# Four-layer graph network on one core: an iota moved, an elementwise product given to ScalarE, list decoding reordered, and semaphore clears put elsewhere

### Which function is being tuned?

```python
h = jnp.maximum(_layernorm(x), 0.0)   # ahead of each of the four blocks
# block 0: three relational convolutions, five edge types
sums = segment_sum(h[src], dst * R + edge_types).reshape(N_NODES, R, -1)
mean = sums / jnp.maximum(cnt, 1.0)
h = jnp.einsum('nrd,rde->ne', mean, W) + h @ root + bias
# block 1: sums both ways along the edges, two weights
# block 2: two mean convolutions
# block 3: a scan over the edges in order
def body(out, em):
    m, idx = em
    return (out.at[idx].set(mobius_add(out[idx], m)), None)
```

### What does the change do?

Six edits. The `count_to` iota moves from the end of GpSimd's program in the first stage to the other iotas near its start (and the counts of `made` follow). The `node` iota moves behind the identity's select. ScalarE makes the upper part of `h`, which VectorE made. VectorE makes the lower part, the additions of the root product and the decodings in a new order. The scale has a semaphore of its own. The overflow block no longer clears the semaphores of the stage ahead of it; the block behind it clears those of both.

```diff
--- before.py
+++ after.py
@@ -75,10 +75,10 @@
 
 
 @contextmanager
-def programs(nc):
-
-
-    if FINISHED:
+def programs(nc, clear=True):
+
+
+    if FINISHED and clear:
         nc.clear_and_free_semaphores(list(FINISHED))
         FINISHED.clear()
     with nc.Block() as block:
@@ -312,6 +312,7 @@
         all_first, shifted, decoded, lists_turned, codes_copied, lows_copied = (
             sem(n) for n in ("all_first", "shifted", "decoded", "lists_turned", "codes_copied", "lows_copied"))
         vec, dev, scaled, normed = sem("vec"), sem("dev"), sem("scaled"), sem("normed")
+        scale_set, upper_done, lower_done = sem("scale_set"), sem("upper_done"), sem("lower_done")
         turned, copied, rooted, added = sem("turned"), sem("copied"), sem("rooted"), sem("added")
         filled, keyed, key_out, sized, summed_w = sem("filled"), sem("keyed"), sem("key_out"), sem("sized"), sem("summed_w")
         w_turns, w_copied = sem("w_turns"), sem("w_copied")
@@ -347,11 +348,11 @@
             def _(pool):
                 pool.memset(ident[:, :], 0.0).then_inc(ident_made, 1)
                 pool.memset(ones[:, :], 1.0).then_inc(ident_made, 1)
-                pool.iota(node[:, :], [[P, T]], base=0, channel_multiplier=1,
-                          allow_small_or_imprecise_dtypes=True).then_inc(numbered, 1)
                 pool.wait_ge(ident_made, 2)
                 pool.affine_select(out=ident[:, :], in_=ident[:, :], compare_op=ALU.not_equal, fill=1.0,
                                    base=0, pattern=[[-1, P]], channel_multiplier=1).then_inc(ident_made, 1)
+                pool.iota(node[:, :], [[P, T]], base=0, channel_multiplier=1,
+                          allow_small_or_imprecise_dtypes=True).then_inc(numbered, 1)
                 pool.memset(x_sb[:, T - 1, :], 0.0).then_inc(cleared, 1)
                 pool.memset(zero_i[:, :], 0).then_inc(made, 1)
                 pool.memset(ident_h[:, :], 0.0).then_inc(made, 1)
@@ -363,7 +364,9 @@
                           allow_small_or_imprecise_dtypes=True).then_inc(made, 1)
                 pool.iota(record[:, :, 0], [[P, T]], base=0, channel_multiplier=1,
                           allow_small_or_imprecise_dtypes=True).then_inc(made, 1)
-                pool.wait_ge(made, 8)
+                pool.iota(m["count_to"][:, :, :], [[1, P], [0, RUN]], base=0, channel_multiplier=0,
+                          allow_small_or_imprecise_dtypes=True).then_inc(made, 1)
+                pool.wait_ge(made, 9)
                 for x, base_, step, of in ((ident_h, 0, 1, -1), (next_one, -1, 1, -1), (wrap, 1 - P, -P, 1)):
                     pool.affine_select(out=x[:, :], in_=x[:, :], compare_op=ALU.not_equal, fill=1.0,
                                        base=base_, pattern=[[of, P]], channel_multiplier=step).then_inc(made, 1)
@@ -380,8 +383,6 @@
                                                 bass.IndirectOffsetOnAxis(first_edge[:, t:t + 1], 0)).then_inc(fetched[t // 10], 16)
                 pool.wait_ge(filled, 1)
                 pool.partition_all_reduce(most_all[:, :], most[:, :], P, bass.bass_isa.ReduceOp.max).then_inc(filled, 1)
-                pool.iota(m["count_to"][:, :, :], [[1, P], [0, RUN]], base=0, channel_multiplier=0,
-                          allow_small_or_imprecise_dtypes=True).then_inc(made, 1)
 
             @block.scalar
             def _(act):
@@ -406,6 +407,9 @@
                     act.wait_ge(turned, q + 1)
                     act.activation(h_t[:, 4 * q:4 * q + n, :], psum[6 + q % 2][:, 0:n * P].rearrange("p (t n) -> p t n", n=P),
                                    ACT.Copy).then_inc(copied, 1)
+                act.wait_ge(scale_set, 1)
+                act.activation(parts[0][:, :, 0, :], h[:, :, :], ACT.Copy, scale=m["scales"][:, 0:1]).then_inc(upper_done, 1)
+                act.wait_ge(lower_done, 1)
                 act.wait_ge(w_turns, 2)
                 act.activation(m["w_turned"][:, :, :], psum[0][:, 0:2 * P].rearrange("p (t n) -> p t n", n=P),
                                ACT.Copy).then_inc(w_copied, 1)
@@ -422,8 +426,8 @@
                 dve.wait_ge(ident_made, 3)
                 for j in range(SPLITS):
                     dve.tensor_scalar(spread[:, j, :], ident[0:SP_, 0:SP_], sample[:, j:j + 1], None, ALU.mult).then_inc(spread_done, 1)
-                for x, value in ((m["scales"], NORM_SCALE), (m["unscales"], 1.0 / NORM_SCALE)):
-                    v(dve.memset(x[:, :], value))
+                dve.memset(m["scales"][:, :], NORM_SCALE).then_inc(scale_set, 1)
+                v(dve.memset(m["unscales"][:, :], 1.0 / NORM_SCALE))
                 v(dve.memset(m["one_col"][:, :, :], 1.0))
                 v(dve.memset(m["cnt_o"][:, :, :], 0.0))
                 v(dve.memset(key[:, :], 0.0))
@@ -463,7 +467,7 @@
                 dve.wait_ge(ws, 16 * 13)
                 for to, of, n in ((0, m["w_rel"], 3 * R), (3 * R, m["w_root"], 3), (3 * R + 3, m["w_two"], 2)):
                     v(dve.scalar_tensor_tensor(sizes[:, to:to + n, :], of[:, 0:n, :], -1.0, of[:, 0:n, :], ALU.mult, ALU.max))
-                dve.wait_ge(made, 11)
+                dve.wait_ge(made, 12)
                 dve.wait_ge(shifted, 1)
                 v.chain(dve.tensor_tensor(deg[:, 0:T], nexts, first_f[:, :], ALU.subtract))
                 dve.tensor_reduce(most[:, :], deg[:, 0:T], AX.X, ALU.max).then_inc(filled, 1)
@@ -529,20 +533,27 @@
                     dve.tensor_copy(code_t[:, t0:t1, :], psum[3][:, 0:(t1 - t0) * NB // 2].bitcast(HF).rearrange("p (t n) -> p t n", n=NB)) \
                         .then_inc(codes_copied, 1)
 
-                dve.wait_ge(normed, T)
-                split(dve, v, parts[0][:, :, :, :], h[:, :, :], m["scales"][:, 0:1])
+                def add_roots(a, b):
+                    for q in range(a, b):
+                        n = min(4, T - 4 * q)
+                        dve.wait_ge(rooted, q + 1)
+                        dve.tensor_tensor(base[:, 4 * q:4 * q + n, :],
+                                          psum[4 + q % 2][:, 0:n * D].rearrange("p (t n) -> p t n", n=D),
+                                          m["bias_0"][:, 0:1, :].broadcast_to([P, n, D]), ALU.add).then_inc(added, 1)
+
+                add_roots(0, 2)
                 decode(0)
-                for q in range(QUADS):
-                    n = min(4, T - 4 * q)
-                    dve.wait_ge(rooted, q + 1)
-                    dve.tensor_tensor(base[:, 4 * q:4 * q + n, :],
-                                      psum[4 + q % 2][:, 0:n * D].rearrange("p (t n) -> p t n", n=D),
-                                      m["bias_0"][:, 0:1, :].broadcast_to([P, n, D]), ALU.add).then_inc(added, 1)
+                add_roots(2, 4)
+                dve.wait_ge(upper_done, 1)
+                dve.wait_ge(scale_set, 1)
+                dve.scalar_tensor_tensor(parts[0][:, :, 1, :], h[:, :, :], m["scales"][:, 0:1], parts[0][:, :, 0, :],
+                                         ALU.mult, ALU.subtract).then_inc(lower_done, 1)
+                decode(1)
+                take_codes(0)
+                add_roots(4, QUADS)
                 v(dve.tensor_tensor(m["bias_1"][:, 0], m["bias_1"][:, 0], m["bias_1"][:, 1], ALU.add))
-                take_codes(0)
-                decode(1)
+                decode(2)
                 take_codes(1)
-                decode(2)
                 dve.wait_ge(filled, 2)
                 v(dve.tensor_scalar(m["past_kb"][:, :], most_all[:, :], -float(KB), 0.0, ALU.add, ALU.max))
                 take_codes(2)
@@ -562,7 +573,7 @@
                     last.then_inc(turned, 1)
                 pe.wait_ge(all_first, 1)
                 pe.wait_ge(listable, CHUNKS)
-                pe.wait_ge(made, 11)
+                pe.wait_ge(made, 12)
                 pe.matmul(nexts, next_one[:, :], first_x[:, 0:T], start=True, stop=False)
                 pe.matmul(nexts, wrap[:, :], first_x[:, 1:T + 1], start=False, stop=True).then_inc(shifted, 1)
                 pe.wait_ge(ws, 16 * 13)
@@ -957,7 +968,7 @@
         numbered, hots, back, picked, turned, copied, multiplied, added = (
             sem(n) for n in ("numbered", "hots", "back", "picked", "turned", "copied", "multiplied", "added"))
 
-        with programs(nc) as block:
+        with programs(nc, clear=False) as block:
             @block.sync
             def _(sync):
                 past = sync.value_load(past_kb[0:1, 0:1], min_val=0, max_val=E)
```

### Where does the old version spend its time?

The page is one execution under the profiler, slowest core; times in us unless marked ns, Lnnn a source line. Parts: engine busy times, 40 slices in busy tenths (PEclk is TensorE's granted clock), DMA queues, the critical chain, the costliest instruction groups (busy, mean ns, idle before and its releaser), DMA issues. The chain is left out here.

```text
span 3121.0 us, 48595 instructions
## 1 busy us (share of the span) xinstructions
PE 1653.9 (53%) x14526; PEld 1129.9 (36%) x14526; DVE 2021.5 (65%) x9316; ACT 846.4 (27%) x1810; POOL 1034.8 (33%) x1090
## 2 busy tenths in 40 slices
PE   1599999997999989999777870000000000000000
PEld 1499999993555545555554440000000000000000
DVE  7799999983443401112452232688888898888885
ACT  1377777760000000101011010222232222222331
POOL 6300000000000051000000056777777777777741
PEclk8799999998999999999898895555555555555555
DMA  4145545458888689885854563222222222222210
GB/s 110 57 190 230 211 196 235 200 212 308 275 280 268 197 271 314 272 275 173 326 204 178 187 217 87 54 55 55 55 54 54 55 54 55 54 55 55 52 35 14
DMA packets 227636, 485.92 MB, mean 156 GB/s; under 512 B 25664, under 2 KB 180414, under 8 KB 221062
## 3 DMA queue, kind: packets, MB, share of 16 engines
q1 hardware_dynamic: 188918, 411.27, 37.0%
q0 software_dynamic: 34624, 70.83, 9.9%
q10 hardware_dynamic: 3920, 2.03, 0.2%
HBM read 356.13 MB, written 127.95 MB: 155 GB/s over the span
## 5 line engine op out<-in xcount | busy, mean ns | idle before, releaser
L1325 PE MATMUL bank<-l_slot,parts 128*128 128x512 f16 (+2 forms) x4550 | 906.8, 358 | 42.3 <-DMA l_slot<-adj 24.3
L1677 POOL DMA_INDIRECT g_ring<-table,g_source x764 | 726.0, 950 | 261.9 <-issue 234.7
L1325 PEld LDWEIGHTS bank<-l_slot,parts 128*128 128x128 f16 x4550 | 407.6, 99 | 479.7 <-DMA l_slot<-adj 25.7
L821 ACT ACTIVATE b_batch<-bank 128x1000 f16<-128x1000 f32 (+1 forms) x400 | 393.2, 988 | 171.1 <-PE bank L860 165.7
L874 PE MATMUL bank<-b_batch,parts 128*128 128x128 f16 (+1 forms) x6250 | 401.4, 218 | 2.0 <-issue 2.0
L874 PEld LDWEIGHTS bank<-b_batch,parts 128*128 128x128 f16 x6250 | 372.1, 98 | 14.4 <-issue 2.1
L1739 ACT ACTIVATE parts<-g_ring,g_c 128x128 f32<-128x128 f32 x764 | 227.3, 386 | 411.2 <-DVE g_c L1897 411.2
L1431 DVE SCALAR_TENSOR_TENSOR l_acc<-bank,rcnt,l_acc 128x128 f32<-128x128 f32 x200 | 56.9, 344 | 425.4 <-PE bank L1336 425.4
L1487 POOL CAST place_i<-place 128x25 int32<-128x25 f32 x1 | 0.2, 205 | 979.1 <-POOLq L84 979.1
L1365 ACT ACTIVATE l_sums<-bank,unscales 128x512 f32<-128x512 f32 (+2 forms) x91 | 57.8, 635 | 935.0 <-PE bank L1325 935.0
L1913 DVE SCALAR_TENSOR_TENSOR bank<-bank,g_ab,parts 128x128 f32<-128x128 f32 x876 | 242.6, 351 | 55.0 <-ACT parts L1739 51.2
(11 more groups left out here) (298 smaller groups left out, 2112.7 us busy)
## 6 DMA issues: line engine op xcount, KB each, us to landing
l_slot<-adj SPq DMA_DIRECT2D x60, 1664.0 KB, 7.3
adj<-b_batch SPq DMA_DIRECT2D x49, 2000.0 KB, 9.7
l_slot<-adj SPq DMA_DIRECT2D x60, 1536.0 KB, 6.9
l_slot<-sum_adj SPq DMA_DIRECT2D x18, 1664.0 KB, 9.1
l_slot<-sum_adj SPq DMA_DIRECT2D x18, 1536.0 KB, 9.5
sum_adj<-b_total SPq DMA_DIRECT2D x25, 800.0 KB, 12.5
g_ring<-table,g_source POOLq DMA_INDIRECT x764, 2.6
l_column<-sum_adj SPq DMA_DIRECT2D x6, 1664.0 KB, 13.6
```

Source lines behind the costliest of these rows:

```text
L821: act.activation(batch[:, e, 0:n, :, at:at + 4], counts.rearrange("p n (h c) -> p h c n", h=n), ACT.Copy).then_inc(evicted, 1)
L1325: one = pe.matmul(bank, now[:, a, part, :], slot[hb % slots][:, 0:n, (a - a0) * WIDE:(a - a0 + 1) * WIDE], start=(k == 0 and a == 0 and pa ...
L1677: pool.indirect_dma_start(l.ring[:, k, t, :], None, table, bass.IndirectOffsetOnAxis(l.source[:, k, t:t + 1], 0)) \
```

### How long did it take before?

| | us |
|---|---|
| median of 3 runs | 3120.44 |
| lowest and highest | 3119.37, 3120.90 |
| the profiled execution's own time | 3123.16 |
| its span | 3121.0 |

### What happened to the run time?

Run time stayed within half a per cent, down by 0.2%.

| | us |
|---|---|
| before, median of 11 runs | 3120.44 (3117.39 to 3123.99) |
| changed, median of 11 runs | 3113.23 (3110.99 to 3116.71) |
| ratio, 95% interval | 0.998 [0.9971, 0.9989] |
| profiled execution: time, span | 3115.68, 3113.8 |

The change makes the kernel 7.2 us faster by the medians, 3.4 to 9.0 us by the interval of the ratio.

What follows compares the result with a forecast made beforehand. The prediction took the first 110 us as bound by waits between GpSimd and VectorE, the block ending with whichever engine ends last; 6 + 2 + 1 + 2 = 11 us gave 3109 us, range 3103 to 3116 us.

Steps and rivals of the forecast that it cites:

- four terms of the sum: End of the first stage 6 us, its start 2 us, clears behind it 1 us, clears ahead of five later layers 2 us.
- the end of the stage: First stage: its end passes from GpSimd's iota at 103.99 us to VectorE at about 98 us, about 6 us earlier.
- the other three: First stage's start 2 us, clearing behind that stage 1 us, clearing ahead of the five later layers 2 us.
- VectorE's part: End of first stage: upper-part product, 3.54 us, goes to ScalarE; VectorE's end moves from 101.37 to about 98 us.
- The start of the stage: First stage: VectorE's comparison begins at about 12.8 instead of 16.14 us; up to 3.3 us, counted as 2 us.
- The condition: Start of first stage: the select needs no wait like the first iota's 11.45 us; held somewhat likelier than not.
- The clears of the semaphores: Short overflow block: without clearing, 1 us gained behind the first stage and about 0.4 us for each of five layers.
- The later stages: Stages bound by TensorE and GpSimd's gathers: same instructions, so they should only shift.

### Why the prediction came out as it did

The kernel became 7.2 us faster by the medians (3120.44 to 3113.23 us, ratio 0.998 [0.9971, 0.9989]); forecast were 11 us (3109 us, 3103 to 3116 us). The direction and the range held, but all four terms of the sum were mis-sized: the first (the end of the stage, 6 us) came to 8.9 us, and the other three (5 us together) to next to nothing. That the errors had opposite signs and the time stayed inside the range is in part luck.

**The main cause.** The iota that writes `count_to` no longer stands behind GpSimd's reduce at the end of the first stage, where it waited 7.63 us and took 1.52 us and so held back the end of the stage. With only this iota moved back to the end, the rest of the change was worth nothing that could be told from zero (3119.16 us, ratio 0.9993 [0.9983, 1.0002]); with only the iota moved in the kernel before, the time was 3115.42 us (0.9982 [0.9972, 0.9992]), 5.2 us of the 6.1 to 7.2 us that the whole change won in two sets of runs. The wait belongs to the reduce ahead of the iota: with the iota at the end and the reduce taken out, the iota started right behind the last gather, without a wait. The first call of freshly loaded code on GpSimd costs about 6 us with no instruction to show for it, says the Trainium skill, "GPSIMD Engine Reference", Instruction dispatch; the trace agrees in size ahead of the reduce (5.9 to 6.2 us) and has 7.0 to 7.6 us ahead of the iota behind it. That code is loaded in these waits is not shown by any run here.

**The end of the stage, forecast 6 us: right in kind, too small.** The forecast took the iota's end, 103.99 us, as the end before, and VectorE's last copy, about 98 us, as the end after. VectorE's copy did move to 97.0 us. But the stage ends with GpSimd's drain in both kernels, at 108.2 us before and at 99.3 us after, 8.9 us earlier. The step that failed was to read an engine's end from its last busy row: 4.2 us of drain behind the iota, and 4.1 us behind the reduce, show only on the sequencer's rows. With the reduce (the maximum over all partitions) left out of the changed kernel the drain ended at 92.9 us, VectorE ended the stage at 97.3 us, and the next one started 2.3 us later, at 99.6 us.

**VectorE's part, forecast 3.54 us off its end: about right.** Giving the product for the upper part of `h` to ScalarE (3.54 us on VectorE, 2.96 us there) and the new order make VectorE end 4 to 5 us earlier. From 69.3 us on VectorE's chain is 4.25 us shorter in the changed kernel: 3.54 us less work, and its waits in that stretch sum to 4.8 us instead of 5.4 us; no run separates the two edits. Only 2.2 to 3.0 us of it are used: with the iota's move alone the next stage started at 104.5 us, with the whole change at 101.5 to 102.3 us. GpSimd's drain caps the rest. In the time this part is not told apart from nothing (3115.42 us with the iota's move alone, 3113.23 and 3114.53 us with the whole change, the intervals of the ratios overlap). It is worth nothing before the iota has moved; the two edits work on two engines that end one behind the other.

**The start of the stage, forecast 2 us of at most 3.3: missed, 0.2 us.** The condition was that the identity's select needs no wait such as the first iota's. It does: the wait (11.45 us before, 9.8 us after) stood ahead of whichever of the two came first. From the end of that wait on, the new order of the two won nothing: VectorE's first comparison started 3.6 us behind the end of the wait in either order where the long `count_to` iota stood late (12.52 to 16.14 us in the kernel before, 11.21 to 14.84 us in the changed kernel with this iota at the end), and 5.1 us behind it in either order where it stood early (10.85 to 15.94 us, and 11.50 to 16.59 us with the iota's move alone). When the wait ends differs from profile to profile, from 11.50 to 12.52 us with the node iota first and from 10.84 to 11.21 us with the select first. Whether the order shortens the wait is not shown by two profiles of the old order. What is shown is a cost of the early iota of up to 1.5 us: in the changed kernel it ran from 12.24 to 13.77 us beside VectorE's five small products with the identity, and one of them took 1.84 us. They took 2.6 to 2.8 us together in all five profiles with the iota early and 1.2 to 1.3 us in the three with it late. The Trainium skill, "GPSIMD Engine Reference", Specifications, says that GpSimd shares its SBUF interfaces with VectorE, with contention where a VectorE instruction runs in a two-port mode or has two SBUF inputs. The slow product agrees with a shared interface, though no run shows in which mode it ran or which port it waited for.

**The clears of the semaphores, forecast 1 + 2 us: missed, nothing.** The forecast took part of each short gap between stages for the clears. With them put back ahead of the overflow block the kernel took 3113.71 us, and the gap between two layers was 1.82 us, against 1.81 us both in the kernel before and in the changed one. The gap of 2.16 us that the forecast started from was 1.83 us and 2.06 us in two profiles of the changed kernel and 1.95 us with the clears put back, so it moves without them. The difference of the first gap, 6.35 us before against 4.5 us after, was no sign of the clears either: it was measured from the last busy row of two different engines.

**The later stages, forecast to shift only: right but for 1 to 3 us.** The next stage started 8.1 to 8.8 us earlier and the time fell by 6.1 to 7.2 us in two sets of runs of the same kernel. Over all the variants the lead at this start and the lead in the time go together (1.7 and 1.4, 5.8 and 5.2, 10.7 and 11.7 us). The stage behind it took 607.5 us in one profile of the changed kernel, 604.4 us in another, and 604.1 us in the kernel before. The work at its end took 16.2 us where the granted clock was 0.88 and 0.50, and 14.6 us where it was 1.00 and 0.90. Over eight profiles the length goes with the start: 605.9 to 607.6 us in the four that started before 102 us, 604.1 to 605.1 us in the four that started later. So an earlier start may lose 1 to 3 us again in this stage; single profiles do not settle it, and the cause stays open.

### What carries over to other kernels?

Where a block ends with a barrier, look up each engine's drain and the semaphores behind it, and count the end of a stage from there; the last busy row of GpSimd was 4.1 to 4.2 us too early at the end of this kernel's first stage, and a gap that seems to follow the wrong engine points to it. Look at the order of kinds of instruction on GpSimd: one iota behind a reduce came with a wait of 7.0 to 7.6 us, and behind a gather with none; to move it alone brought the next stage 5.8 us forward. When two edits of a change meet in the same microseconds on neighbouring engines, price them together, since an instruction that has gone from the end may slow what stands at its new place.

### What was not expected of the hardware?

- GpSimd's drain at the end of the first stage ended 4.1 to 4.2 us after its last instruction, whether that was an iota, a reduce or an indirect gather. Behind the memsets of the next stage it ended within 0.1 us, as VectorE's did behind its last copy. What the 4 us are stays open.
- GpSimd's first select or iota of the program waited 9.8 to 11.5 us, after two memsets that had run at 0.7 to 1.1 us. Whichever of the two kinds came first had the wait, and the other followed at once.
- Five VectorE products of 80x80 elements took 2.6 to 2.8 us where a GpSimd iota of 1.5 us ran beside them, and 1.2 to 1.3 us without it.
